# Four reordered instructions per step of a graph network's edge passes: variance, product, scaling and count products

## The chip, the cores and the metric

One of the eight cores of a Trainium2 chip runs the whole program. The metric is the device time of one execution in microseconds (us); lower is better. The engines are TensorE (PE in the profile), VectorE (DVE), ScalarE (ACT), GpSimd (POOL) and the DMA queues, of which SyncE (SP) issues most.

## What is computed

The reference applies four graph layers to 3125 nodes of 64 features and 103125 edges (sorted by target), each followed by a residual and a layer norm: a two-layer graph attention network, a two-layer transformer convolution, a point transformer, and two rounds of degree-normalised averaging. The first three gather a row per edge and take a softmax over the edges of each target. The point transformer also needs a small network of each edge's three coordinates, which depends on nothing else:

```
d = gelu(layer_norm(x @ Wd1 + bd1, g1, b1))
d = gelu(layer_norm(d @ Wd2 + bd2, g2, b2))
logits = w1[target] - w2[source] + d      # softmax over the edges of a target
out = segment_sum(a * (w3[source] + d), target)
x = layer_norm(x + out)
```

The last layer is `emb_1 = segment_sum(h[row] * norm, col)`, twice.

## The kernel before

The edges lie in two streams of 52224 (the second one reversed), one on each half of the 128 partitions, and a pass walks 102 steps of 512 edges per stream. There are five such passes, in this order: gat1, gat2 (attention), tc1, tc2 (transformer convolution) and pt (point transformer). Two last passes, gc1 and gc2, replace the sums of the fourth layer by products with a dense matrix of edge counts.

In every step c of the five passes:

- GpSimd gathers the 8 x 128 source rows of a step (L557), up to three steps ahead: a buffer is free again when TensorE has turned its rows (`values_turned`). SyncE loads the indices (L505), the flags and the target rows (L524, L528), each behind a wait for an earlier step.
- TensorE, in its order in `step` (L638): score (tc only), `turn_back(c-2, 1)`, `turn_sources(c+1)` (waits for the gathered rows), `turn_targets(c+2)`, `turn_back(c-1, 0)`. `turn_back` (L631 to L635) turns one half of the finished sums back for the store.
- VectorE (L710): combine with the target's term (L721), spread the targets (L707), weigh (L768), running maximum (L742), denominators (L776), difference (L749), numerators (L782) and, in gat, the kept maximum (L760).
- ScalarE (L827): `evacuate(c-2, 1)` with the issue of the store (L818, L824), `exponentiate(c)` (L801 to L808), `evacuate(c-1, 0)`.

Every engine works through its queue in the order written; an instruction that waits on a semaphore holds all behind it.

The two gat passes also carry the point transformer's network, one layer m of 512 edges in most steps (none in the odd steps below 7). It uses one PSUM bank, so its operations form a chain. In step c: TensorE's product (L303, `mlp_product`) waits for the scaling of the layer before, ScalarE keeps it and squares it (L311, L315, end of its step c), TensorE sums the squares in step c+1 (L320, `mlp_variance`), ScalarE takes the root ahead of its exponentials (L324, L326, `mlp_root`), VectorE scales (L331, `mlp_scale`) in step c+1, and the next product may run. At the end of ScalarE's steps with c divisible by 3 comes a batch of three GELUs between two table loads (L335 to L345, `mlp_gelus`).

The three other passes carry the counting of edges for gc1 and gc2, two slots per step: VectorE builds one-hot rows (L460, L462, f16), TensorE multiplies them (L474, `count_product`), VectorE adds the product to a running block (L485, `count_add`), SyncE stores finished blocks (L496). Slot (c, -1) is added by VectorE after the difference of step c and slot (c, -2) after the weighing; the one-hot rows of a slot wait for the product two slots earlier.

Of the kernel before, what the change touches and what calls it, by code (L numbers as in the profile page):

```python
# [41 lines left out]
COUNTED = ["tc1", "tc2", "pt"]  # L42
# [43 lines left out]
def build(nc, a):  # L86
# [25 lines left out]
    with ctx:  # L112
# [142 lines left out]
        first = parts(scratch[2])  # L255
# [210 lines left out]
        def count_product(pe, kind, it, c, k):  # L466

            if not started(kind, it, c, k):
                return
            m, r = slot(kind, it, c, k), (2 * c + k) % 2  # L470
            pe.wait_ge(sem("window_hots"), m + 1)
            need(pe, "window_added", m)
            for h in range(2):
                last = pe.matmul(pC[:, 0:COLS], low[r][:, h, :], high[r][:, h, :], start=h == 0, stop=h == 1)  # L474
            last.then_inc(sem("window_products"), 1)
# [89 lines left out]
        def pass_pe(pe, kind):  # L565
# [50 lines left out]
            def turn_back(it, c, k):  # L616

                s = c % U
                n = count(kind, it, c)
                pe.wait_ge(sem("denominated"), n)  # L620
                pe.wait_ge(sem("numerated"), n)
                if gat:
                    pe.wait_ge(sem("topped"), n)
                need(pe, "evacuated", 2 * n - 2 + k)
                out = pN[:, :].rearrange("p (j c h f) -> p j c h f", j=2, c=2, h=2)
                for i in range(2):
                    j = 2 * k + i
                    part = den[s][:, T * j:T * j + T]
                    if gat:

                        pe.matmul(out[:, i, :, 1, :], part, even, start=True, stop=False)  # L631
                        pe.matmul(out[:, i, :, 1, :], M[s][:, T * j:T * j + T], odd, start=False, stop=True)  # L632
                    else:
                        pe.transpose(out[:, i, :, 1, :], part, ident)  # L634
                    last = pe.transpose(out[:, i, :, 0, :], num[s][:, T * j:T * j + T], ident)  # L635
                last.then_inc(sem("turned_back"), 1)

            def step(it, c, first, last):  # L638
                if kind in ("tc1", "tc2"):
                    score(it, c)  # L640
                if not (isinstance(it, int) and B * it + c < 2):
                    turn_back(it, c - 2, 1)
                if not last:
                    turn_sources(it, c + 1)
                if kind in COUNTED:
                    count_product(pe, kind, it, c, -1)
                if c + 2 < G:
                    turn_targets(it, c + 2)
                if gat and mlp_here(it, c - 1):
                    mlp_variance(pe, kind, it, c - 1)  # L650
                if gat and mlp_here(it, c):
                    mlp_product(pe, kind, it, c)
                if not first:
                    turn_back(it, c - 1, 0)
                if kind in COUNTED:
                    count_product(pe, kind, it, c, 0)

            turn_targets(0, 0)
            turn_sources(0, 0)
# [37 lines left out]
        def pass_dve(dve, kind):  # L697
# [12 lines left out]
            def step(it, c, first, last):  # L710
# [33 lines left out]
                if not first:  # L744
# [3 lines left out]
                need(dve, "rectified", 2 * (n - 1))  # L748
                dve.tensor_tensor(dl[:, :], logit[:, :], Nx[s][:, 0:W], ALU.subtract) \  # L749
                    .then_inc(sem("differences"), 1)  # L750
                if gat and mlp_here(it, c - 1):
                    mlp_scale(dve, kind, it, c - 1)
                if kind in COUNTED:
                    count_add(dve, kind, it, c, -1)
                    count_build(dve, kind, it, c, 1)
# [2 lines left out]
                if gat:  # L758
                    need(dve, "turned_back", 2 * (n - U))
                    dve.tensor_tensor(M[s][:, :], logit[:, :], Nx[s][:, 0:W], ALU.max).then_inc(sem("topped"), 1)  # L760

            def weigh(it, c):
                s = c % U
# [902 lines left out]
```

## Time and profile before

| | |
|---|---|
| Time before, median of 3 runs (lowest to highest) | 6871.5 us (6868.29 to 6872.67) |
| The profiled execution: its own time | 6874.77 us |
| Its span, first to last instruction | 6872.9 us |
| Busy: PE, DVE, ACT, POOL | 67%, 72%, 40%, 61% |
| gat1 and gat2: VectorE's first to last combine | 1242.3 us and 1241.9 us |
| tc1, tc2, pt: the same | 1039.7, 1054.8 and 1057.5 us |

The profile counts an engine as busy while it executes, not while it waits. A line of the waits names the instruction that waited, whose work released it, the total and the number of waits. In a timeline, a bracket is the idle time of the engine just before the instruction and what ended it. TensorE's clock is granted at one of two levels, 1.2 or 2.4 GHz; the profile gives it as a share of the higher one.

### The profile page before, as it was taken

What the parts mean: (1) busy time and instruction counts of PE and PEld (TensorE: products, weight loads), DVE (VectorE), ACT (ScalarE), POOL (GpSimd) and SP (SyncE); (2) the same over time, 40 slices, a digit from 0 to 9 for tenths busy, and PEclk for the clock granted to TensorE, in tenths of its full rate; (3) what the DMA queues carried; (4) which work ended last, traced back from release to release, by engine and by line L of the source; (5) the groups of instructions that cost most, each with busy time, mean ns of one, the idle gap of its engine ahead of it and who ended that gap; (6) DMA issues with size and microseconds to landing.
All of it is one profiled execution on the core that took longest, in us unless ns stands there. A gap on an engine that the chain in (4) does not pass through costs nothing. (4 is left out here: it accounts for less than half of the span.)

```text
span 6872.9 us, 96129 instructions
## 1 busy us (share of the span) xinstructions
PE 4581.5 (67%) x20660; PEld 3108.1 (45%) x20660; DVE 4946.6 (72%) x8350; ACT 2763.5 (40%) x4598; POOL 4186.7 (61%) x4380
## 2 busy tenths in 40 slices
PE   1666666645666666447777756777775577777588
PEld 1454554524454554324444433444443455555355
DVE  4666666655666666659998975999886589889711
ACT  0566656544656566423333322333332233333200
POOL 3756656637666666357777757777765577777500
PEclk9777777766777777669999987999997688888799
DMA  6555555525555555347776755777664577777665
GB/s 211 147 136 139 135 136 139 139 68 131 139 137 136 137 140 137 86 94 179 179 181 173 181 134 137 179 181 180 173 166 110 125 187 189 188 186 190 171 228 208
DMA packets 1543539, 1067.47 MB, mean 155 GB/s; under 512 B 746802, under 2 KB 1360184, under 8 KB 1543344
## 3 DMA queue, kind: packets, MB, share of 16 engines
q1 hardware_dynamic: 846236, 486.00, 26.3%
q0 software_dynamic: 140192, 282.81, 18.3%
q10 hardware_dynamic: 556916, 296.64, 14.6%
q14 instruction: 144, 1.18, 0.1%
q8 instruction: 51, 0.84, 0.1%
HBM read 686.65 MB, written 463.12 MB: 167 GB/s over the span
## 5 line engine op out<-in xcount | busy, mean ns | idle before, releaser
L557 POOL DMA_INDIRECT rows<-table,ix x4080 | 3897.1, 955 | 1750.9 <-issue 1227.9
L818 ACT ACTIVATE rows<-ps 128x512 f32<-128x512 f32 x1020 | 608.9, 597 | 1053.5 <-PE ps L635 1039.1
L634 PE MATMUL ps<-cst,den 128*128 128x128 f32 x1224 | 385.8, 334 | 834.0 <-DVE num L782 740.2
L583 PEld LDWEIGHTS ps<-cst,rows 128*128 128x128 f32 x4896 | 673.1, 205 | 454.9 <-issue 454.9
L801 ACT ACTIVATE arg<-dl 128x512 f32<-128x512 f32 x510 | 318.0, 624 | 1315.4 <-DVE dl L749 1024.2
L707 DVE TENSOR_TENSOR_SCAN ex<-fl,ex,ps 128x512 f32<-128x512 bf16 x510 | 647.3, 1269 | 217.3 <-PE ps L592 217.3
L331 DVE TENSOR_TENSOR scratch<-scratch,ps 128x512 f32<-128x512 f32 x204 | 140.3, 688 | 837.8 <-ACT ps L326 837.5
L583 PE MATMUL ps<-cst,rows 128*128 128x128 f32 x4896 | 742.8, 297 | 0.0
L634 PEld LDWEIGHTS ps<-cst,den 128*128 128x128 f32 x1224 | 197.0, 161 | 1046.5 <-issue 920.4
L635 PE MATMUL ps<-cst,num 128*128 128x128 f32 x2040 | 663.5, 336 | 0.0
L782 DVE TENSOR_TENSOR_SCAN num<-ps,num,pv 128x512 f32<-128x512 f32 x510 | 649.9, 1274 | 0.0
L742 DVE TENSOR_TENSOR_SCAN Nx<-ps,Nx,fl 128x512 f32<-128x512 f32 x510 | 649.2, 1273 | 0.4 <-PE ps L614 0.4
L776 DVE TENSOR_TENSOR_SCAN den<-ps,den,wt 128x512 f32<-128x512 f32 x510 | 640.4, 1256 | 0.0
L631 PE MATMUL ps<-cst,den 128*128 128x128 f32 x1632 | 489.7, 396 | 184.0 <-ACT rows L818 155.0
L485 DVE SCALAR_TENSOR_TENSOR M<-M,same,ps 128x400 f32<-128x400 f32 x610 | 382.6, 627 | 291.1 <-PE ps L474 238.8
L631 PEld LDWEIGHTS ps<-cst,den 128*128 128x128 f32 x1632 | 369.8, 275 | 472.7 <-issue 308.9
L808 ACT ACTIVATE ps<-arg 128x512 f32<-128x512 f32 x510 | 306.9, 602 | 531.6 <-DVE num L782 526.1
L576 PE MATMUL ps<-ea,we 64*128 64x512 f32 x816 | 469.7, 656 | 0.0
L592 PE MATMUL ps<-cst,xd 128*128 128x128 f32 x2040 | 335.8, 292 | 166.5 <-DMA ea<-in_ea 67.8
L632 PE MATMUL ps<-cst,M 128*128 128x128 f32 x1632 | 439.8, 364 | 0.0
L303 PE MATMUL ps<-h1T,wd 7*128 7x512 f32 x204 | 171.1, 931 | 340.4 <-DVE scratch L331 340.4
L635 PEld LDWEIGHTS ps<-cst,num 128*128 128x128 f32 x2040 | 364.2, 179 | 45.0 <-issue 34.1
(266 smaller groups left out, 8246.9 us busy)
## 6 DMA issues: line engine op xcount, KB each, us to landing
ends<-rows ACTq DMA_DIRECT2D x1020, 256.0 KB
fl<-flags SPq DMA_DIRECT2D x1020, 128.0 KB
xd<-spread SPq DMA_DIRECT2D x1020, 128.0 KB
counts<-M SPq DMA_DIRECT2D x610, 200.0 KB
rows<-table,ix POOLq DMA_INDIRECT x4080
TT<-counts SPq DMA_DIRECT2D x12, 3200.0 KB, 10.9
rows<-counts SPq DMA_DIRECT2D x12, 3200.0 KB, 11.2
spread<-arg SPq DMA_DIRECT2D x51, 512.0 KB, 10.8
```

The source lines that it names most:

```text
L557: pool.indirect_dma_start(out=Gt[s][:, j, h, :], out_offset=None, in_=table[:, :], in_offset=on_axis0(ix[s][:, k:k + 1])) \
L576: pe.matmul(out[:, :], edge[0:ek, :], ea[s][0:ek, :], start=True, stop=False)
L583: last = pe.matmul(cols, rows, ident, start=False, stop=(j == J - 1))
L631: pe.matmul(out[:, i, :, 1, :], part, even, start=True, stop=False)
L632: pe.matmul(out[:, i, :, 1, :], M[s][:, T * j:T * j + T], odd, start=False, stop=True)
L634: pe.transpose(out[:, i, :, 1, :], part, ident)
L635: last = pe.transpose(out[:, i, :, 0, :], num[s][:, T * j:T * j + T], ident)
L707: dve.tensor_tensor_scan(ex[s][:, :], fl[s][:, 0:W], pX[:, :], ex[s - 1][:, W - 1:W], ALU.mult, ALU.add).then_inc(sem("spread_out"), 1)
L742: dve.tensor_tensor_scan(Nx[s][:, 1:W + 1], logit[:, :], fl[s][:, W:2 * W], Nx[s - 1][:, W:W + 1], ALU.max, ALU.add).then_inc(sem("maxima" ...
L776: dve.tensor_tensor_scan(den[s][:, :], decay[:, :], wt[:, :], den[s - 1][:, W - 1:W], ALU.mult, ALU.add).then_inc(sem("denominated"), 1)
L782: dve.tensor_tensor_scan(num[s][:, :], decay[:, :], pv[:, :], num[s - 1][:, W - 1:W], ALU.mult, ALU.add).then_inc(sem("numerated"), 1)
L818: act.activation(O[s][:, :, 2 * k:2 * k + 2, :], pN[:, :].rearrange("p (j c f) -> p c j f", j=2, c=2), ACT.Copy) \
```

## The change

Within a step the same instructions are issued, in another order. On TensorE, in the passes that count, `count_product(c, -1)` goes ahead of `turn_sources` and `count_product(c, 0)` ahead of `turn_back(c-1, 0)`. In the gat passes `mlp_variance(c-1)` goes ahead of `turn_sources`, and `mlp_product(c)` goes behind `turn_back(c-1, 0)`, to the end of the step. On VectorE `mlp_scale(c-1)` goes from behind the difference to the end of the step, behind numerators and kept maximum. The waits travel with their instructions; none is added or taken away.

```diff
                 if not (isinstance(it, int) and B * it + c < 2):
                     turn_back(it, c - 2, 1)
+                if kind in COUNTED:
+                    count_product(pe, kind, it, c, -1)
+                if gat and mlp_here(it, c - 1):
+                    mlp_variance(pe, kind, it, c - 1)
                 if not last:
                     turn_sources(it, c + 1)
-                if kind in COUNTED:
-                    count_product(pe, kind, it, c, -1)
                 if c + 2 < G:
                     turn_targets(it, c + 2)
-                if gat and mlp_here(it, c - 1):
-                    mlp_variance(pe, kind, it, c - 1)
+                if kind in COUNTED:
+                    count_product(pe, kind, it, c, 0)
+                if not first:
+                    turn_back(it, c - 1, 0)
                 if gat and mlp_here(it, c):
                     mlp_product(pe, kind, it, c)
-                if not first:
-                    turn_back(it, c - 1, 0)
-                if kind in COUNTED:
-                    count_product(pe, kind, it, c, 0)
...
                 dve.tensor_tensor(dl[:, :], logit[:, :], Nx[s][:, 0:W], ALU.subtract) \
                     .then_inc(sem("differences"), 1)
-                if gat and mlp_here(it, c - 1):
-                    mlp_scale(dve, kind, it, c - 1)
...
                     dve.tensor_tensor(M[s][:, :], logit[:, :], Nx[s][:, 0:W], ALU.max).then_inc(sem("topped"), 1)
+                    if mlp_here(it, c - 1):
+                        mlp_scale(dve, kind, it, c - 1)
```

## Rows read from the trace of the kernel before

**Rows 1.** Part 1 of the page: busy time, share of the span, instructions.

```profile
PE 4581.5 (67%) x20660; PEld 3108.1 (45%) x20660; DVE 4946.6 (72%) x8350; ACT 2763.5 (40%) x4598; POOL 4186.7 (61%) x4380
```

**Rows 2.** Stretches of gat1, tc1, pt: busy PE, PEld, DVE, ACT, POOL; clock, DMA.

```profile
300.00:1400.00 1100.00, 750.95 (x3161) 552.77 (x3160) 739.91 (x966) 665.40 (x1025) 675.53 (x706) 0.73 0.54 138
...
3050.00:4050.00 1000.00, 743.69 (x3686) 465.15 (x3686) 916.83 (x1748) 347.26 (x584) 739.93 (x778) 0.98 0.72 179
...
5450.00:6450.00 1000.00, 727.67 (x3439) 503.45 (x3438) 898.38 (x1713) 340.71 (x572) 725.62 (x765) 0.83 0.72 189
```

**Rows 3.** Line L721 in gat1, gat2, tc1, tc2, pt: durations, first and last start.

```profile
L721 DVE TENSOR_TENSOR sr<-ps,ex x102: 676/680/692, 181.7 to 1424.0; 128x512 f32<-128x512 f32 x102
...
L721 DVE TENSOR_TENSOR sr<-ps,ex x102: 679/682/692, 1585.0 to 2826.9; 128x512 f32<-128x512 f32 x102
...
L721 DVE TENSOR_TENSOR sr<-ps,ex x102: 656/661/692, 3032.1 to 4071.8; 128x512 f32<-128x512 f32 x102
...
L721 DVE TENSOR_TENSOR sr<-ps,ex x102: 654/660/691, 4193.9 to 5248.7; 128x512 f32<-128x512 f32 x102
...
L721 DVE TENSOR_TENSOR ps<-ps,ex x102: 665/670/699, 5415.3 to 6472.8; 128x512 f32<-128x512 f32 x102
```

**Rows 4.** Waits of the whole run: total us, times, longest.

```profile
DVE scratch L331 <- ACT ps L326: 837.5, 202, 8.8
...
POOL rows L557 <- DMA ix<-in_src_g: 520.0, 172, 7.4
...
ACT msq L324 <- PE ps L320: 303.2, 138, 6.4
...
DVE M L485 <- PE ps L474: 238.8, 264, 6.7
```

**Rows 5.** Timeline of gat1, a step with a GELU batch: start, duration, instruction.

```profile
810.35 0.68 DVE L721 TENSOR_TENSOR sr<-ps,ex 128x512 f32<-128x512 f32 x1
...
811.94 0.68 ACT L311 ACTIVATE scratch<-ps,pv 128x512 f32<-128x512 f32 x1
...
815.17 0.94 POOL L557 DMA_INDIRECT rows<-table,ix  x1 [0.30 <-issue]
...
818.14 0.60 ACT L818 ACTIVATE rows<-ps 128x512 f32<-128x512 f32 x1
...
821.23 0.69 DVE L331 TENSOR_TENSOR scratch<-scratch,ps 128x512 f32<-128x512 f32 x1 [4.82 <-ACT ps L326]
...
822.06 2.04 PE L303 MATMUL ps<-h1T,wd 7*128 7x512 f32 x2 [6.33 <-DVE scratch L331]
...
823.61 0.68 DVE L721 TENSOR_TENSOR sr<-ps,ex 128x512 f32<-128x512 f32 x1
...
826.66 0.60 ACT L818 ACTIVATE rows<-ps 128x512 f32<-128x512 f32 x1 [2.91 <-PE ps L635]
```

**Rows 6.** The same timeline, end of the step before: product and turn back.

```profile
808.80 1.10 PE L303 MATMUL ps<-scratch,wd 128*128 128x512 f32 x2 [2.22 <-DVE scratch L331]
...
810.04 0.48 PE L631 MATMUL ps<-cst,den 128*128 128x128 f32 x2
...
811.45 0.60 ACT L818 ACTIVATE rows<-ps 128x512 f32<-128x512 f32 x1 [0.96 <-PE ps L635]
```

**Rows 7.** Timeline of one step of tc1.

```profile
3308.24 0.66 DVE L721 TENSOR_TENSOR sr<-ps,ex 128x512 f32<-128x512 f32 x1
...
3310.59 0.62 DVE L485 SCALAR_TENSOR_TENSOR M<-M,same,ps 128x400 f32<-128x400 f32 x1
...
3314.02 1.21 PE L583 MATMUL ps<-cst,rows 128*128 128x128 f32 x8
...
3315.71 0.63 DVE L485 SCALAR_TENSOR_TENSOR M<-M,same,ps 128x400 f32<-128x400 f32 x1 [0.54 <-PE ps L474]
...
3317.02 1.03 POOL L557 DMA_INDIRECT rows<-table,ix  x1 [0.30 <-issue]
...
3318.34 0.66 DVE L721 TENSOR_TENSOR sr<-ps,ex 128x512 f32<-128x512 f32 x1
```

## The prediction

> **What bounds the kernel now.** Read the page's busy shares first: no engine is above 72% [rows 1], so nothing is saturated over the whole run and the question is which wait ends last in each pass. Next, the busy times by stretch [rows 2]. In gat1 every engine is idle about a third of the time or more (PE 751, DVE 740, ACT 665, POOL 676 us of 1100): a chain of waits, not an engine, sets the step. In tc1 VectorE is busy 917 and in pt 898 of 1000 us, and POOL issues 778 and 765 gathers. A gather in full flow is 0.94 us and 0.30 us of issue, so 1.25 us with rounding [rows 5]; 778 of them fill 972 us of 1000. So the counting passes are close to what GpSimd can issue. In gat1, 706 gathers x 1.25 = 882 of 1100 us: it has room.
>
> Then the first and last combine of each pass [rows 3], each over 101 steps: (1424.0 - 181.7) / 101 = 12.30 us a step in gat1, 12.30 in gat2, 10.29 in tc1, 10.44 in tc2, 10.47 in pt. GpSimd's own floor is 8 x 1.25 = 10.0 us. These five numbers hold most of the argument: 2.3 us a step above the floor in the two gat passes, 0.3 to 0.5 in the other three.
>
> Last, the waits [rows 4]. VectorE loses 837.5 us in 202 waits of L331 for ScalarE's root: 4.1 us for each of the 204 layers. GpSimd loses 520.0 us waiting for indices, which is the same slack seen from its side. In a timeline of gat1 the chain can be followed [rows 5, 6]: the step from 810.35 to 823.61 is 13.26 us, of which VectorE stands 4.82 us before the scaling. What remains, 13.26 - 4.82 = 8.44 us, is VectorE's work in a step. While it stands there, the numerators and the kept maximum wait behind the scaling in its queue, and `turn_back(c-1, 0)` on TensorE stands behind a product that also waits for the scaling (6.33 us idle ahead of L303).
>
> **The change part by part, gat passes.** Nothing is added or removed; four things move.
>
> (1) The scaling goes behind numerators and maximum. These cost 823.61 - 821.23 - about 0.6 for the scaling = 1.8 us of VectorE [rows 5], and now run while the root is being made. The scaling falls due 8.44 - 0.6 = 7.8 us after the step's start instead of some 6.0. Behind it in VectorE's queue now stands the next combine, so a root that is later still costs its full lateness, as before.
>
> (2) The product goes behind `turn_back(c-1, 0)`, which no longer waits for the scaling. The turn back takes 811.45 - 810.04 = 1.4 us at the full clock, 826.66 - (822.06 + 2.04) = 2.5 us at the half one [rows 5, 6]; it now fits under the scaling. Who waits for the later product: ScalarE's L311, which is last in its step, and, behind it in TensorE's queue, `turn_back(c-1, 1)`, which needs an evacuation (0.60 us) that runs beside the product.
>
> (3) The variance goes ahead of the turned rows, so the root no longer waits for them. ScalarE waited 303.2 us for L320, in 138 of 204 layers [rows 4]; in the other third it had the GELU batch and came late by itself, and there this move gives nothing. The price: `turn_sources` now stands behind the variance, which waits for the squares. Those take two passes like L311's 0.68 after the product, and the product starts at the new step's beginning; with a variance of the product's size and 1.2 us for eight turned blocks (as L583 in [rows 7]) rows are turned 0.2 + 1.1 + 1.4 + 1.1 + 1.2 = 5.0 us into the step at full clock and some 8 at half, and the step lasts 8.4 or more: covered, at half clock barely.
>
> What is late next? From the start of L311 to the scaling a GELU step takes 821.23 - 811.94 = 9.29 us [rows 5], and all of it is ScalarE's own queue (squares, batch, evacuation, store issue, root), so the reordering leaves it. The product ends 1.3 us (full clock, 1.10 and a handover) to 3.1 us after the step starts (rows turned late or half clock, 2.04) [rows 5, 6], so the scaling comes at 10.6 to 12.4 us, 2.8 to 4.6 late; that step takes 11.2 to 13.0. In a step without a batch the part after the squares is evacuation to scaling, 821.23 - 818.14 = 3.1, behind 1.4 to 2.5 of turn back: 4.5 to 5.6 after L311, so the scaling is ready at 5.8 to 8.7 against due at 7.8, and the step takes 8.4 to 9.3. Three steps sum to 28.0 at best and 31.6 at worst: 9.3 to 10.5 a step. GpSimd's 10.0 is then above the lower end and becomes the bound; the spare of the two light steps pays for the batch, not always fully. I take **10.4 us**, with ends 10.0 and 10.7: near the upper half, since TensorE's clock stood at 0.73 here [rows 2] and rows that arrive late leave gaps again.
>
> TensorE can carry that: 751 us busy in 1100 / 12.49 = 88 steps is 8.5 us a step at 0.73, under 10.4 [rows 2].
>
> How many steps gain: the first eight already ran at the floor. The 6-step pattern of the rest averages 12.49 us (the whole pass has 1242.3 us; eight steps at 10.0 leave 1162 for 93). So (12.49 - 10.4) x 93 = 194 us a pass, **389 for two**; at the ends 463 and 333.
>
> **The counting passes.** Count product (c, -1) stood behind `turn_sources`; VectorE waited 0.54 us for it in the step shown [rows 7] and 238.8 us in 264 waits in all [rows 4]. It now runs as soon as the addition of slot (c, -2) is done, at 3310.59 + 0.62, 3.0 us into the step, and the sum it feeds is wanted at 3315.2: hidden. It delays the turned rows by about 1 us (0.5 of waiting, 0.5 of itself); these ended at 3315.2 in a step that ended at 3318.3 [rows 7], so that is covered at full clock, and shows as a wait of the next combine or spread at half clock. Product (c, 0) goes into the gap in which TensorE waited for the numerators. VectorE's loop falls from 10.10 to 10.10 - 0.54 = 9.56 us, and GpSimd takes over at 10.0 or a little more. So of 238.8 us not all can be had: down to 10.1 a step it is 101 x (0.19 + 0.34 + 0.37) = 91 us. Low end: nothing, or a loss of about 30 us if half-clock stretches cost 1 us more in ten steps of each pass. I take two thirds, **60 us**.
>
> A gather beside the f16 one-hot builds took 1.03 us instead of 0.94 [rows 5, 7], so GpSimd's counting step is 8 x 1.25 + 0.09 = 10.1 rather than 10.0; that is why the line above stops at 10.1. The Trainium skill, page "SBUF — State Buffer", section "Who interferes with whom", says that such compares on VectorE can hold the port pair GpSimd needs for writing descriptors, and that whoever comes second blocks. The trace agrees in kind, with 0.09 us; by the rule in its strict form a gather could be pushed back by a whole build at each of the eight builds of a step, and nothing would be left of the 60 us.
>
> **Sum.** 389 + 60 = 449. Against the profiled execution's own time, 6874.8 (span 6872.9 plus 1.9 around it), this gives 6426; that execution lies 3.3 us above the median of the runs, which makes 6422. Predicted: **6425 us**, -6.5%.
>
> **Rivals.**
>
> A. The batch isn't absorbed. Each third step takes 13.0 and the light ones are held to 10.0 by the gathers, so (13.0 + 2 x 10.0) / 3 = 11.0: (12.49 - 11.0) x 93 x 2 = 277, and 30 from the counting passes: 6565. For it: the 9.29 us of ScalarE is untouched. Against: GpSimd is three buffers ahead, so a late step can be caught up at 8.4.
>
> B. All passes at GpSimd's floor: 463 + 91 = 554, 6318. For it: the first eight gat steps run there now. Against: the clock and the batch.
>
> C. Slower. TensorE falls to the half clock for good in gat, because its waits now lie together ahead of the gathered rows. 8.5 us at 0.73 becomes 8.5 x 0.73 / 0.5 = 12.4 us a step, and with an evacuation of 0.6 in series 13.0: (13.0 - 12.49) x 186 = 95 us, with nothing from the counting passes 6970. It decides from a mean clock of about 0.55 down. Against: tc1 has 0.98 and pt 0.83 with about the same busy share per step [rows 2]; a TensorE that is busy throughout its step wouldn't be held at half.
>
> D. The change doesn't do what it says: the scaling isn't late because of TensorE's order but because of ScalarE's queue in every step. Then the root comes as before, only numerators and maximum slip ahead, and `turn_back` with the product gives the time back: within 0.2%, 6870. Against: 138 waits of L324 for the variance.
>
> **Chances.** The forecast (6370 to 6490) 0.55, A 0.22, B 0.13, C 0.05, D 0.05. The range runs from near B to beyond A: 6335 to 6600; C, D and the outer half of B are left out. 0.2% (14 us) is about what a measurement of this kernel can tell from no change. Faster: 0.55 + 0.22 + 0.13 = 0.90; same 0.05; slower 0.05.
>
> **What would show it.** Right: the mean step of gat1 and gat2 (first to last L721) is 10.2 to 10.7; L331's wait falls from 837 us to under 250 and remains in the batch steps only; L324 hardly waits for L320; GpSimd's waits for indices shrink; TensorE begins to wait for gathered rows at L581; L485's wait for L474 goes below 30 us and counting steps come to 10.1 to 10.3. Wrong: a gat step near 11 or more with L331 still waiting in light steps (then the clock or ScalarE's chain, A), L721 waiting for L581 (turned rows behind the variance), or counting steps that don't move although L485 no longer waits.

## The result, and the profile after

The changed kernel takes 6310.96 us (median of 4 runs, 6305.93 to 6314.67) against 6872.09 us before: a ratio of 0.9182, 95% interval 0.9166 to 0.9198. That is 561 us less. The forecast was 6425 us with a range from 6335 to 6600: the direction was right and the gain was sized too small, by 114 us; the time lies 24 us under the range.

The first line to read is the one of the busy shares, as in [rows 1]. Part 1 of the page, changed kernel:

```profile
PE 4474.7 (71%) x20660; PEld 2909.5 (46%) x20660; DVE 4915.0 (78%) x8350; ACT 2744.9 (44%) x4598; POOL 4176.8 (66%) x4380
```

The counts of instructions are those of before. VectorE's, ScalarE's and GpSimd's busy times are within 1% of before too; TensorE's fell by 107 us, and its mean granted clock went from 0.810 to 0.840 of the higher level. The gain is idle time that went away. Where it went away, the combine tells, as in [rows 3]. Line L721 of the changed kernel, one answer for each of gat1, gat2, tc1, tc2, pt; the columns are minimum, median and maximum in ns, then the first and the last start:

```profile
L721 DVE TENSOR_TENSOR sr<-ps,ex x102: 675/683/692, 182.9 to 1198.9; 128x512 f32<-128x512 f32 x102
...
L721 DVE TENSOR_TENSOR sr<-ps,ex x102: 674/683/692, 1360.0 to 2376.2; 128x512 f32<-128x512 f32 x102
...
L721 DVE TENSOR_TENSOR sr<-ps,ex x102: 652/657/691, 2581.3 to 3591.5; 128x512 f32<-128x512 f32 x102
...
L721 DVE TENSOR_TENSOR sr<-ps,ex x102: 652/658/692, 3712.4 to 4727.5; 128x512 f32<-128x512 f32 x102
...
L721 DVE TENSOR_TENSOR ps<-ps,ex x102: 664/667/698, 4893.4 to 5906.6; 128x512 f32<-128x512 f32 x102
```

| pass | first to last combine before | after | a step before | a step after | gain |
|---|---|---|---|---|---|
| gat1 | 1242.3 | 1016.0 | 12.30 | 10.06 | 226.3 |
| gat2 | 1241.9 | 1016.2 | 12.30 | 10.06 | 225.7 |
| tc1 | 1039.7 | 1010.2 | 10.29 | 10.00 | 29.5 |
| tc2 | 1054.8 | 1015.1 | 10.44 | 10.05 | 39.7 |
| pt | 1057.5 | 1013.2 | 10.47 | 10.03 | 44.3 |

The five passes give 565.5 us, of 566.8 by which the span became shorter (6872.9 to 6306.1). Nothing outside of them changed. All five now run at one and the same step, 10.0 to 10.06 us. Five passes that do different work and take the same time point to something that they share. The busy times by stretch, as in [rows 2], name it; gat1, tc1 and pt of the changed kernel, columns as there:

```profile
300.00:1150.00 850.00, 611.00 (x3020) 436.30 (x3019) 706.99 (x923) 628.88 (x980) 645.19 (x673) 0.85 0.66 170
2600.00:3580.00 980.00, 824.91 (x3717) 482.84 (x3715) 913.26 (x1761) 349.56 (x587) 740.56 (x780) 0.92 0.73 184
4910.00:5890.00 980.00, 723.57 (x3504) 488.91 (x3502) 910.51 (x1755) 349.44 (x587) 736.21 (x777) 0.84 0.74 197
```

GpSimd issues 673 gathers in 850 us in gat1: 1.26 us each. In tc1 it is 980 / 780 = 1.26 us and in pt 980 / 777 = 1.26. Eight of them are 10.1 us, about the step. GpSimd is shown as busy only 645 of 850 us, 76%, because the 0.30 us between two gathers count as issue, not as work; a share of 76% is a full engine here.

The waits of the whole run, changed kernel, that answer to [rows 4], and three that grew (total us, times, longest):

```profile
DVE ex L707 <- PE ps L592: 332.0, 100, 45.0
...
PE ps L581 <- DMA rows<-table,ix: 301.0, 125, 5.8
DVE scratch L331 <- ACT ps L326: 298.5, 82, 8.8
...
ACT msq L324 <- PE ps L320: 152.8, 123, 2.2
...
DVE M L485 <- DMA counts<-M: 121.7, 102, 4.4
...
POOL rows L557 <- DMA ix<-in_src_g: 38.5, 89, 2.4
```

VectorE's wait for the root fell from 837.5 to 298.5 us and from 202 layers to 82. GpSimd's wait for indices fell from 520.0 to 38.5 us: it has no slack left. In its place TensorE waits 301.0 us for gathered rows (12.4 before). VectorE's wait of L485 for L474, 238.8 us before, is gone from the list. Two others grew: the spread (L707) waits 332.0 us for turned targets in 100 waits, 217.3 in 11 before, and L485 waits 121.7 us for the store of its block, 44.5 before.

The timeline of gat1, changed kernel, shows one GELU step (701.11 to 712.37, 11.26 us) and the light step behind it (to 720.72, 8.35 us). It answers to [rows 5, 6]:

```profile
701.11 0.68 DVE L721 TENSOR_TENSOR sr<-ps,ex 128x512 f32<-128x512 f32 x1
...
701.41 1.02 PE L303 MATMUL ps<-scratch,wd 128*128 128x512 f32 x2
...
702.48 0.69 ACT L311 ACTIVATE scratch<-ps,pv 128x512 f32<-128x512 f32 x1 [0.26 <-PE ps L303]
...
708.96 1.44 PE L581 MATMUL ps<-cst,rows 128*128 128x128 f32 x8 [3.96 <-DMA rows<-table,ix]
...
711.77 0.69 DVE L331 TENSOR_TENSOR scratch<-scratch,ps 128x512 f32<-128x512 f32 x1 [2.81 <-ACT ps L326]
...
712.37 0.68 DVE L721 TENSOR_TENSOR sr<-ps,ex 128x512 f32<-128x512 f32 x1
...
718.13 1.23 PE L581 MATMUL ps<-cst,rows 128*128 128x128 f32 x8 [1.15 <-DMA rows<-table,ix]
...
720.12 0.68 DVE L331 TENSOR_TENSOR scratch<-scratch,ps 128x512 f32<-128x512 f32 x1
...
720.72 0.68 DVE L721 TENSOR_TENSOR sr<-ps,ex 128x512 f32<-128x512 f32 x1
```

In the GELU step the product ends 1.3 us after the combine, and L311 to L331 is 711.77 - 702.48 = 9.29 us, to the hundredth what it was before. VectorE loses 2.81 us there, and nothing ahead of L331 in the light step. Ahead of L581 TensorE waits for rows in both. So the loop of the network still sets single steps, and the gathers set the mean.

### The profile page after: what moved, and what is told of

It reads as the page before. It is cut to its first block and busy times, and to the rows that moved or that the text cites. A ratio compares the mean times of both kernels' runs of the same rounds, so it can differ in the third digit from the quotient of the medians.

```text
span 6306.1 us, 96129 instructions
## 1 busy us (share of the span) xinstructions
PE 4474.7 (71%) x20660; PEld 2909.5 (46%) x20660; DVE 4915.0 (78%) x8350; ACT 2744.9 (44%) x4598; POOL 4176.8 (66%) x4380
## 5 line engine op out<-in xcount | busy, mean ns | idle before, releaser
L557 POOL DMA_INDIRECT rows<-table,ix x4080 | 3887.3, 953 | 1261.9 <-issue 1218.7
L583 PEld LDWEIGHTS ps<-cst,rows 128*128 128x128 f32 x4896 | 742.4, 224 | 492.3 <-issue 492.3
L707 DVE TENSOR_TENSOR_SCAN ex<-fl,ex,ps 128x512 f32<-128x512 bf16 x510 | 647.1, 1269 | 334.3 <-PE ps L592 332.0
L583 PE MATMUL ps<-cst,rows 128*128 128x128 f32 x4896 | 818.8, 318 | 0.0
L635 PE MATMUL ps<-cst,num 128*128 128x128 f32 x2040 | 566.4, 293 | 0.0
L634 PE MATMUL ps<-cst,den 128*128 128x128 f32 x1224 | 340.8, 303 | 274.8 <-DVE num L782 172.8
L576 PE MATMUL ps<-ea,we 64*128 64x512 f32 x816 | 509.8, 708 | 24.4 <-DMA rows<-table,ix 24.1
L631 PE MATMUL ps<-cst,den 128*128 128x128 f32 x1632 | 403.0, 335 | 170.8 <-ACT rows L818 122.5
L581 PE MATMUL ps<-cst,rows 128*128 128x128 f32 x1632 | 294.3, 335 | 308.7 <-DMA rows<-table,ix 301.0
L592 PE MATMUL ps<-cst,xd 128*128 128x128 f32 x2040 | 360.1, 306 | 168.2 <-DMA ea<-in_ea 67.6
L485 DVE SCALAR_TENSOR_TENSOR M<-M,same,ps 128x400 f32<-128x400 f32 x610 | 377.8, 619 | 121.9 <-DMA counts<-M 121.7
L631 PEld LDWEIGHTS ps<-cst,den 128*128 128x128 f32 x1632 | 299.9, 229 | 372.3 <-ACT rows L818 232.2
L581 PEld LDWEIGHTS ps<-cst,rows 128*128 128x128 f32 x1632 | 253.2, 213 | 469.3 <-DMA rows<-table,ix 286.9
L634 PEld LDWEIGHTS ps<-cst,den 128*128 128x128 f32 x1224 | 179.3, 146 | 533.5 <-issue 324.2
L474 PE MATMUL ps<-sl,low 128*128 128x400 f16 x610 | 175.7, 374 | 299.4 <-DVE M L485 298.0
L331 DVE TENSOR_TENSOR scratch<-scratch,ps 128x512 f32<-128x512 f32 x204 | 139.1, 682 | 299.9 <-ACT ps L326 298.5
## 6 DMA issues: line engine op xcount, KB each, us to landing
rows<-counts SPq DMA_DIRECT2D x12, 3200.0 KB, 11.2
```

Source lines behind the costliest of these rows:

```text
L557: pool.indirect_dma_start(out=Gt[s][:, j, h, :], out_offset=None, in_=table[:, :], in_offset=on_axis0(ix[s][:, k:k + 1])) \
L576: pe.matmul(out[:, :], edge[0:ek, :], ea[s][0:ek, :], start=True, stop=False)
L581: last = pe.transpose(cols, rows, ident)
L583: last = pe.matmul(cols, rows, ident, start=False, stop=(j == J - 1))
L707: dve.tensor_tensor_scan(ex[s][:, :], fl[s][:, 0:W], pX[:, :], ex[s - 1][:, W - 1:W], ALU.mult, ALU.add).then_inc(sem("spread_out"), 1)
```

## The experiments

The theory after the result had three parts: (a) the gat gain comes from the product, the scaling and the turn back, which held each other up in a loop; (b) the counting gain comes from the two count products; (c) all passes now stand at the floor of GpSimd's gathers. Ratios are to the kernel before, with the 95% interval; "a step" is the mean of a pass as in the table above, from one profiled execution. The runs were made in several sets, each on another chip and with the kernel before beside it, so a difference of some 25 us between sets says nothing (the changed kernel itself gave 6310.96 and, in another set, 6286.38). The diffs are cut: where a block is shown only in its new place, the same lines go from the old one.

### The two halves of the change

The gat moves alone:

```diff
+                if gat and mlp_here(it, c - 1):
+                    mlp_variance(pe, kind, it, c - 1)
                 if not last:
                     turn_sources(it, c + 1)
...
+                if gat and mlp_here(it, c):
+                    mlp_product(pe, kind, it, c)
                 if kind in COUNTED:
                     count_product(pe, kind, it, c, 0)
...
+                    if mlp_here(it, c - 1):
+                        mlp_scale(dve, kind, it, c - 1)
```

> The three moves of the gat passes alone (variance ahead of the turned rows, product last, scaling last); the counting passes stay as in the kernel before. Theory (the gathers are the floor): gat1 and gat2 come to the 10.06 us a step of the changed kernel, 226 us less each, and tc1, tc2 and pt keep 1040, 1055 and 1058 us: 6872 - 452 = 6420. Rival (the parts share a cause, such as the clock or the DMA load): the counting passes get faster or slower too, and the sum of this run's gain and that of the counts alone differs from 561 by more than 20 us.

Measured: 6400.3 us, 0.9319 (0.9281 to 0.9358); a step of 10.04 and 10.10 us in gat1 and gat2, and of 10.31, 10.39 and 10.35 in the counting passes.

The count products alone:

```diff
+                if kind in COUNTED:
+                    count_product(pe, kind, it, c, -1)
                 if not last:
                     turn_sources(it, c + 1)
...
+                if kind in COUNTED:
+                    count_product(pe, kind, it, c, 0)
                 if not first:
                     turn_back(it, c - 1, 0)
```

> The two count products alone, ahead of turned rows and turn back; the gat passes stay as before. Theory: the three counting passes come to some 10.03 us a step, 30 + 40 + 44 = 114 us less: 6758. By the prediction on record they would stop at 10.1 us, held by the gathers beside f16 builds, with two thirds of 91 us: 6811. Rival (the gain needs the gat passes): under 20 us.

Measured: 6754.5 us, 0.9825 (0.9793 to 0.9858); 12.35 and 12.30 us in gat, 9.99 in each counting pass. The gains are 471 and 117 us. Their sum, 588, is 27 us more than both together gave, so by the 20 us that the first expectation set, the rival is not excluded by the sum alone. It lies within what the runs of before spread in that set (6852 to 6898), and the passes tell more. With the gat moves alone the three counting passes took 3136 us together, against 3152 before; in the other runs below that leave their order and their gathers alone they took 3132 to 3173. With the count products alone the gat passes took 4.6 and 0.8 us more than before. Each half acts in its own passes, as far as this spread can tell.

### Which of the three gat moves does it

The variance alone:

```diff
+                if gat and mlp_here(it, c - 1):
+                    mlp_variance(pe, kind, it, c - 1)
                 if not last:
                     turn_sources(it, c + 1)
...
-                if gat and mlp_here(it, c - 1):
-                    mlp_variance(pe, kind, it, c - 1)
```

> The variance alone goes ahead of the turned rows; product and scaling stay. Theory: the light steps lose the wait of the root for turned rows and targets (1.7 us at full clock, 2.9 at half), the steps with a GELU batch lose nothing: 136 x 1.7 to 2.2 = 230 to 300 us less, 6570 to 6640. Rival (the product's wait holds the chain whatever the variance does): within 30 us of 6872.

Measured: 6659.0 us, 0.9687 (0.9647 to 0.9727), 11.27 and 11.38 us a gat step: a gain of 212 us, a little under the least that was expected. Scaling and product last, with the variance left where it was:

```diff
-                if gat and mlp_here(it, c):
-                    mlp_product(pe, kind, it, c)
                 if not first:
                     turn_back(it, c - 1, 0)
+                if gat and mlp_here(it, c):
+                    mlp_product(pe, kind, it, c)
...
+                    if mlp_here(it, c - 1):
+                        mlp_scale(dve, kind, it, c - 1)
```

> Scaling last on VectorE and product last on TensorE, the variance still behind the turned rows. Theory (both together take the turn back and the numerators off the chain; the variance's wait for rows is only latency, which the gathers' three buffers can lead by): near the gat floor, 6420 to 6480. Rival (the root's wait for the variance, 303 us in all, is the main term): it keeps most of that wait, 6600 or more.

Measured: 6414.7 us, 0.9331 (0.9291 to 0.9371), 10.06 and 10.08 us a gat step. All three moves gave 6400.3 in the same set (6394 to 6428), and the two gat passes took 2033 us here and 2034 there. So with the other two in place the variance's move is worth nothing that these runs can tell, though alone it is worth 212 us. The waits of this kernel show that its place still matters to ScalarE:

```profile
DVE scratch L331 <- ACT ps L326: 381.0, 154, 8.8
ACT msq L324 <- PE ps L320: 355.3, 151, 6.9
```

ScalarE waits 355.3 us for the variance here against 152.8 in the changed kernel, and the pass takes the same time. If the gathers set that time, the wait lies under them; the runs with seven gathers below test this.

Scaling alone, and product alone (each the part of the diff above that bears its name):

```diff
+                    if mlp_here(it, c - 1):
+                        mlp_scale(dve, kind, it, c - 1)
```

> The scaling alone goes last on VectorE; on TensorE nothing moves. Theory (the loop is scaling, product, turn back, evacuation, turn back, turned rows, variance, root, and the numerators aren't on it, since the turn back stands behind the product anyway): within 40 us of 6872. Rival (the 1.8 us of numerators and maximum behind the scaling are paid in each of 204 steps): 6872 - 363 = 6509.

Measured: 6900.4 us, 1.0053 (1.0026 to 1.0081): 23 us slower.

```diff
-                if gat and mlp_here(it, c):
-                    mlp_product(pe, kind, it, c)
                 if not first:
                     turn_back(it, c - 1, 0)
+                if gat and mlp_here(it, c):
+                    mlp_product(pe, kind, it, c)
```

> The product alone goes last on TensorE; the scaling stays ahead of numerators and maximum. Theory (the turn back still waits for the numerators, which still stand behind the scaling, and the product now runs between two turn backs): within 60 us of 6872, rather above. Rival (the product's place is the main term, as both with the scaling gave 457 us): at least 200 us less.

Measured: 7012.0 us, 1.0219 (1.0160 to 1.0277), 12.93 and 12.89 us a gat step: 135 us slower, more than twice what was thought possible. Two moves that cost 23 and 135 us singly gain 456 together. The timelines tell why. With the scaling alone moved (gat1):

```profile
747.55 1.27 DVE L782 TENSOR_TENSOR_SCAN num<-ps,num,pv 128x512 f32<-128x512 f32 x1
...
753.82 0.69 DVE L331 TENSOR_TENSOR scratch<-scratch,ps 128x512 f32<-128x512 f32 x1 [4.42 <-ACT ps L326]
...
754.65 2.04 PE L303 MATMUL ps<-h1T,wd 7*128 7x512 f32 x2 [6.33 <-DVE scratch L331]
...
756.62 0.50 PEld L631 LDWEIGHTS ps<-cst,den 128*128 128x128 f32 x2 [1.50 <-issue]
```

The numerators begin at 747.55, 6.3 us ahead of the scaling: VectorE's side is cured. But on TensorE the turn back at 756.62 still stands behind the product, and so still comes after the scaling. With the product alone moved (gat1):

```profile
759.93 0.69 DVE L331 TENSOR_TENSOR scratch<-scratch,ps 128x512 f32<-128x512 f32 x1 [4.16 <-ACT ps L326]
...
760.54 1.28 DVE L782 TENSOR_TENSOR_SCAN num<-ps,num,pv 128x512 f32<-128x512 f32 x1
...
762.01 0.48 PE L631 MATMUL ps<-cst,den 128*128 128x128 f32 x2 [3.47 <-issue]
...
763.22 1.02 PE L303 MATMUL ps<-scratch,wd 128*128 128x512 f32 x2
```

Now TensorE's queue is cured and VectorE's is not: the turn back wants the numerators, and these stand behind the scaling. The product, which needs only the scaling, waits for the turn back as well and starts 763.22 - 759.93 = 3.3 us after the scaling began, where it was 0.83 us before [rows 5]. The path scaling, turn back goes through VectorE's queue and through TensorE's; cutting one leaves the other.

If so, the scaling's move should free nothing on top of the variance either, as long as the product stands ahead of the turn back. Variance and scaling moved, product left:

```diff
+                if gat and mlp_here(it, c - 1):
+                    mlp_variance(pe, kind, it, c - 1)
                 if not last:
                     turn_sources(it, c + 1)
...
+                    if mlp_here(it, c - 1):
+                        mlp_scale(dve, kind, it, c - 1)
```

> Variance ahead and scaling last, the product stays ahead of the turn back. Theory (while the product stands ahead of the turn back, the turn back waits for the scaling, and moving the scaling behind the numerators frees nothing): as with the variance alone, 6640 to 6690. Rival (the scaling's place gives its own 1.8 us a step once the root is early): 6500 or less.

Measured: 6638.5 us, 0.9659 (0.9631 to 0.9687), beside 0.9687 (0.9647 to 0.9727) for the variance alone: no difference that the intervals tell (11.19 and 11.22 us a gat step, beside 11.27 and 11.38). Without the product's move the scaling's frees next to nothing.

### Which count product does it

Only the product of slot (c, -1) moved ahead of `turn_sources`:

```diff
+                if kind in COUNTED:
+                    count_product(pe, kind, it, c, -1)
                 if not last:
                     turn_sources(it, c + 1)
```

> Count product (c, -1) alone goes ahead of the turned rows; (c, 0) stays behind the turn back; gat as before. Theory (one loop: numerators, turn back, product (c, 0), score, turn back, turned rows, product (c, -1), addition; taking either product out of it frees the 0.54 us that VectorE waits): nearly all of the 117 us of both, 6755 to 6790. Rival (each product is worth its own half): 6815.

Measured: 6753.7 us, 0.9827 (0.9798 to 0.9855), counting steps of 10.04, 10.04 and 9.97 us: the whole gain of both. Only the product of slot (c, 0) moved ahead of `turn_back`:

```diff
+                if kind in COUNTED:
+                    count_product(pe, kind, it, c, 0)
                 if not first:
                     turn_back(it, c - 1, 0)
```

> Count product (c, 0) alone goes ahead of the turn back; (c, -1) stays behind the turned rows. Theory (the same loop is shortened by the 0.5 us of this product, just the wait of 0.54): most of the 117 us, less where TensorE is at half clock and the turned rows are long: 6760 to 6810. Rival (VectorE waits only for (c, -1), so the other one's place is nothing): within 20 us of 6872.

Measured: 6878.8 us, 1.0029 (1.0012 to 1.0046). The thought that either would do fell; the rival, no change, was right for the sum, with if anything a small loss. TensorE's timeline of this kernel in tc1 shows why:

```profile
3311.40 1.21 PE L583 MATMUL ps<-cst,rows 128*128 128x128 f32 x8
3312.44 0.50 PE L474 MATMUL ps<-sl,low 128*128 128x400 f16 x2
3312.78 0.60 PE L592 MATMUL ps<-cst,xd 128*128 128x128 f32 x4
3313.87 0.50 PE L474 MATMUL ps<-dc,low 128*128 128x400 f16 x2 [0.49 <-DVE M L485]
3316.14 0.32 PE L634 MATMUL ps<-cst,den 128*128 128x128 f32 x1 [1.78 <-DVE num L782]
```

Product (c, -1), the first of the two L474, still comes after the turned rows, and so does VectorE's addition of it; product (c, 0) waits for that addition, and the turn back that it went ahead of was not late anyway (it waits 1.78 us for the numerators). VectorE still waits 270.4 us for L474, where it waited 238.8 before. The same stretch of the changed kernel has product (c, -1) ahead of the rows:

```profile
3004.07 0.51 PE L474 MATMUL ps<-sl,low 128*128 128x400 f16 x2 [0.56 <-DVE M L485]
3004.51 1.12 PE L576 MATMUL ps<-ea,we 64*128 64x512 f32 x2
3005.56 1.21 PE L583 MATMUL ps<-cst,rows 128*128 128x128 f32 x8
```

The sum hides parts that differ: tc1 and tc2 took 7 and 20 us less than before (10.22 and 10.25 us a step), pt 29 us more (10.76). In pt VectorE's wait for L474 grew from 78.2 to 129.2 us and GpSimd's for turned rows from 1.2 to 34.1; why there and not in tc was not followed.

### Is the floor the gathers

Every step from the fourth of each pass on issues seven gathers instead of eight, and the counts that SyncE and TensorE wait for are lowered to match; the block of rows that is left out stays as it was. In the kernel before:

```diff
                         k = h * J + j
+                        if k == 7 and (c >= U or not isinstance(it, int)):
+                            continue
```

> The kernel before with seven gathers a step, as in the run beside it. Theory (its gat steps are set by the chain through the root, its counting steps by the product behind the turned rows): gat stays at 12.3, counting steps lose no more than their delays, 6872 to 6830. Rival (GpSimd bounds the kernel before too): 510 x 1.25 = 637 us less in all, or 380 in the counting passes alone.

Measured: 6864.8 us, 0.9986 (0.9968 to 1.0004): nothing, and GpSimd's wait for indices grew from 520.0 to 1172.3 us. The kernel before was not bound by its gathers. The same edit in the changed kernel:

> The changed kernel with seven gathers a step instead of eight from the fourth step of a pass on (a block of rows stays stale); everything else runs. Theory (the gathers are the bound of every step): the floor falls to 8.75 us, the step until the next bound: gat to 9.3 (one step of 11.26 with a batch and two of 8.35), counting passes to 9.4 to 9.56, 202 x 0.7 + 303 x 0.55 = 308 us less, about 6000. Rival (a chain in the kernel sets the 10.06, as in the prediction's 10.4, and the likeness to the floor is chance): within 50 us of 6311.

Measured: 6133.2 us, 0.8938 (0.8903 to 0.8973). The combines of gat1 and tc1 in this kernel (L727 is the combine here):

```profile
L727 DVE TENSOR_TENSOR sr<-ps,ex x102: 677/683/691, 182.5 to 1127.1; 128x512 f32<-128x512 f32 x102
...
L727 DVE TENSOR_TENSOR sr<-ps,ex x102: 653/657/691, 2438.3 to 3432.1; 128x512 f32<-128x512 f32 x102
```

With the floor lowered to 8.8 us, gat1 takes 944.6 / 101 = 9.35 us a step (gat2 9.36): that is the network's own loop, and in gat the changed kernel was bound by its gathers. The counting passes missed the expectation (9.4 to 9.56): 993.8 / 101 = 9.84 in tc1, 9.89 and 9.99 in tc2 and pt, which is 16, 16 and 5 us less per pass. Two executions of the changed kernel differ by 3 to 4 us in each of these passes. So tc1 and tc2 stood only just on the gathers, and for pt it isn't shown: its own loop is as long as the floor. That loop is mostly VectorE's work. In tc1 it is busy 929.22 of 980 us (2450 to 3430), which is 9.33 of the 9.84 us; waits for turned targets (29.4 us in the pass) and for the store of the counts (24.3) are nearly all of the rest. So less came off than was expected: some 180 us, where some 310 had been thought possible.

The variance put back behind the turned rows and targets, with seven gathers:

```diff
-                if gat and mlp_here(it, c - 1):
-                    mlp_variance(pe, kind, it, c - 1)
                 if not last:
                     turn_sources(it, c + 1)
                 if c + 2 < G:
                     turn_targets(it, c + 2)
+                if gat and mlp_here(it, c - 1):
+                    mlp_variance(pe, kind, it, c - 1)
```

> The changed kernel with seven gathers a step and the variance behind the turned rows again; a block of rows stays stale. With eight gathers the variance's place was worth nothing, which the gathers' floor may have hidden. Theory (after its product ScalarE has an evacuation and a store issue to do anyway, 1.74 us, and the scaling falls due late): within 60 us of the 6133 with the variance ahead. Rival (only the floor hid it; turned rows and targets add 1.7 us at full clock and 2.9 at half to the root): 0.8 us a gat step or more, 6290 and above.

Measured: 6215.7 us, 0.9044 (0.9017 to 0.9070), 9.85 and 9.88 us a gat step. The variance's place is worth 0.5 us a step of the network's loop, more than expected and less than the rival had; with eight gathers this is hidden.

What the counting loop at 9.9 us is made of: with seven gathers, `turn_targets` ahead of `turn_sources` in the passes that count:

```diff
+                if not gat and c + 2 < G:
+                    turn_targets(it, c + 2)
                 if not last:
                     turn_sources(it, c + 1)
-                if c + 2 < G:
+                if gat and c + 2 < G:
                     turn_targets(it, c + 2)
```

> The changed kernel with seven gathers a step and, in the counting passes, the targets' turn ahead of the turned rows; a block of rows stays stale. Theory (at half clock the turned rows are long and VectorE's spread waits for the targets behind them, which is what keeps the counting passes at 9.9 with seven gathers): 9.6 us a step, 303 x 0.3 = 90 us less than 6133, 6040. Rival (the loop is held by VectorE's own 9.3 us and the waits for the stores of the counts): within 25 us of 6133.

Measured: 6081.7 us, 0.8856 (0.8817 to 0.8896): 9.61, 9.66 and 9.90 us in tc1, tc2 and pt, 52 us less than without, between the theory (90) and the rival (25). VectorE's spread, whose wait for targets fell from 278.3 to 214.6 us, was a part of that loop.

### Less to gather

Last, versions that might beat the changed kernel. The changed kernel again, for comparison on the same chip:

> The changed kernel itself, as the yardstick for the two runs beside it: 6311.

Measured: 6286.4 us, 0.9153 (0.9124 to 0.9182). In gat2, tc1, tc2 and pt the second stream's four gathers of the first two steps fetch only padding; here they are not issued:

The waits for the gathers are lowered to match.

```diff
+        def padded(kind, c):
+
+            return kind != "gat1" and c % U < 2
...
                 for h in range(2):
+                    if h and padded(kind, c) and isinstance(it, int) and c < U:
+                        continue
```

> The changed kernel without the four gathers of the second stream in steps 0 and 1 of gat2, tc1, tc2 and pt: those 1024 edges are padding, and their rows go into no node. Theory (the gathers are the bound from the first step to the last): 4 x 8 x 1.25 = 40 us less, 6271. Rival (in the first steps the spread targets or the start of the chain are late anyway, and the later steps have no room): within 10 us of 6311.

Measured: 6315.4 us, 0.9197 (0.9166 to 0.9228): 29 us slower than the changed kernel beside it, where the theory had 40 less and the rival no more than 10 either way. The combines of tc1, first this kernel's (L731):

```profile
L731 DVE TENSOR_TENSOR sr<-ps,ex x102: 652/658/691, 2560.9 to 3611.8; 128x512 f32<-128x512 f32 x102
```

and the changed kernel's beside it:

```profile
L721 DVE TENSOR_TENSOR sr<-ps,ex x102: 653/658/692, 2574.7 to 3582.2; 128x512 f32<-128x512 f32 x102
```

The pass begins 14 us earlier and takes 43 us longer, 10.41 us a step. With targets first as well:

> As e13, with the targets' turn ahead of the turned rows in the counting passes. Theory (the gathers' floor hides the targets' place): as e13, 6271 within 10 us. Rival (late steps at half clock still cost the floor some): 20 us or more below e13.

Measured: 6308.0 us, 0.9187 (0.9157 to 0.9217), tc1 again 10.37 us. With eight gathers the order of the targets gives no more than the runs of the two spread (6307 to 6322 and 6303 to 6313), and tc1's loss stays. VectorE's wait of the count block for its store is longer in the first of the two (154.4 us against 103.2 in the changed kernel), most of it in tc1 (58.3 against 21.8), where GpSimd's wait for indices is longer too (37.6 against 4.2). Whether these are cause or sign was not settled. No version that does all of the work beat the changed kernel.

## Why the prediction was wrong in its size

**What bounds it.** Right: gat was set by a chain of waits and not by an engine (seven gathers gave nothing before), and the counting passes were near GpSimd's floor. All passes went to about that floor of 8 x 1.25 = 10.0 us, though pt would stand there by its own loop too. The sentence "the first eight already ran at the floor" reads an average: these steps of gat1 took 7.75 to 14.71 us, 80.4 together, and take 76.1 after the change.

**Parts (1) and (2), scaling and product.** The mechanism was right: numerators and turn back had stood behind the scaling in two queues. But the prediction wrote of them as two parts, and they are one: +23 and +135 us singly, -456 together. That the turn back "now fits under the scaling" holds in the timelines only when both are moved.

**Part (3), the variance.** The 303.2 us of ScalarE's wait for L320 were read as a separate gain. It is one only where the loop sets the step: 212 us alone, 0.5 us a step with seven gathers, and nothing that shows beside the other two moves. The price that was feared, turned rows behind the variance, came to little: the combine waits 47.7 us for L581, in 30 steps.

**The step that failed: the choice inside the range of the gat chain.** The prediction had "28.0 at best and 31.6 at worst: 9.3 to 10.5 a step" and took "10.4 us, with ends 10.0 and 10.7: near the upper half, since TensorE's clock stood at 0.73 here [rows 2] and rows that arrive late leave gaps again". The two passes measured 10.06. The chain's own step is 9.35 us, measured with seven gathers: the lower end. In the GELU step shown the product ends 1.3 us after the combine, as the lower end had it, and the clock did not stay where it stood: 0.85 in gat1 after, 0.73 before (0.72 with the product alone moved, 0.86 with product and scaling, both from 300 to 1150 us). A clock that was low while TensorE waited in a loop was carried over to a kernel without that loop; how much of the 1.05 us between 10.4 and 9.35 is the clock's was not measured apart. With a chain of 9.35 below it, gat runs at the gathers' own pace: eight at the 1.26 us measured above are 10.1, and late rows add nothing that shows. The gain is 452 us instead of 389, near the end that was worked out as 463.

**The second: "GpSimd's counting step is 8 x 1.25 + 0.09 = 10.1 rather than 10.0".** It measured 10.00 to 10.05. The 0.09 came from one gather of 1.03 us beside one of 0.94 [rows 5, 7]. Take all 796 gathers of tc1 between its first and last combine. In the kernel before, the 451 that ran beside no one-hot build took 0.943 us on average and 0.953 at most, the 345 that ran beside one 0.966: some 0.08 us a step. In the changed kernel it is 521 of 0.944 and 275 of 0.961: some 0.05 us a step. The means of whole passes hide it: 740.56 / 780 = 0.949 us in tc1 and 645.19 / 673 = 0.959 in gat1, where no build runs. A single long gather is found in either, the longest of all in gat1. The changed kernel's line L557 in tc1, and in gat1:

```profile
L557 POOL DMA_INDIRECT rows<-table,ix x816: 940/944/1081, 2555.8 to 3581.3; - x164
...
L557 POOL DMA_INDIRECT rows<-table,ix x802: 940/944/1503, 179.3 to 1191.3; - x161
```

For gat1 has a disturber of its own. VectorE's copy L735 (one column, SBUF to SBUF, 0.14 us) carries the running maximum from step to step. Of the 802 gathers of that line, the 701 beside no such copy took 0.944 us on average and 0.961 at most. Of the 101 beside one, 31 took over 1.00, and each of the 31 ended 0.15 to 0.16 us after the copy did. The longest of them:

```profile
582.43 1.50 POOL L557 DMA_INDIRECT rows<-table,ix  x1 [0.30 <-issue]
...
583.63 0.14 DVE L735 COPY Nx<-Nx 128x1 f32<-128x1 f32 x1
```

The 101 took 1.064 us on average; 101 x 0.12 = 12 us a gat pass, of the engine that bounds it, is an estimate of what the copy costs. In tc1 it has a part too: of the 275 gathers beside a build, the 73 that also ran beside the copy took 1.003 us, the other 202 took 0.946. In the kernel before, where the builds fall at other times, those beside a build alone took 0.960. All this is read from times; no run moved a build or the copy. So the sentence that the trace agrees in kind with the Trainium skill, page "SBUF — State Buffer", section "Who interferes with whom", stands, though it was read off one instruction. By that page of the Trainium skill, such builds on VectorE can hold back GpSimd's writing of descriptors. The trace agrees, with 0.02 us a gather beside a build on average, and not with a whole build each time.

Taking "two thirds" of 91 for clock losses cost another 31 us: the counting passes gave 113.5 us instead of 60. The clock did fall in tc1, from 0.98 to 0.92, and the price that was named did show, as the longer waits of the spread; under the gathers it cost little: with the targets first nothing that shows comes off at eight gathers a step, and 52 us at seven. All of the gain is the product of slot (c, -1), whose reasoning was right; that of slot (c, 0), told as going into a gap, adds up to none of its own.

**A third, without effect on the time.** "VectorE's loop falls from 10.10 to 10.10 - 0.54 = 9.56 us" took the wait of 0.54 off and put no new wait into the sum. With seven gathers the loop took 9.84 to 9.99. The floor hid this only just: the loop lies 0.2 us a step or less below it.

**Rivals.** B, all passes at GpSimd's floor, gave 6318 and was true but for 7 us; it had 0.13. In that there is some luck: its gat part was 11 us too large and its counting part 22 too small. Its own grounds against it, "the clock and the batch", were the two that failed: the clock rose in gat, and the batch's 11.26 us are caught up by light steps of 8.35. A needed gat steps of 11.0 us, C steps of 13.0 and a clock of about 0.55; neither came. D had its ground for it in ScalarE's queue, which does hold 9.29 us as before, but only in the steps with a batch.

**What was to show it.** As foreseen: GpSimd's waits for indices shrink, L581 begins to wait for rows, L485 no longer waits for L474. Not as foreseen: gat steps of 10.06 us (10.2 to 10.7 was given) and counting steps of 10.00 to 10.05 (10.1 to 10.3); L331 still waits 298.5 us (under 250 was given) in 82 steps, and L324 waits for L320 in 123 layers, though at most 2.2 us; and L485 waits for the store of its block. In gat these waits lie under the gathers, since seven gathers bring the step to 9.35 us with the network's waits still there.

## What to carry to other kernels

When an instruction stands late because of two queues, moving it in one of them shows nothing or a loss; look for the second queue before the first move is dropped. When a chain falls below a shared floor, forecast the floor plus a few hundredths rather than a point between chain and floor, and don't carry the clock of the waiting kernel over to one that no longer waits. Take an instruction's price from all of its executions in a stretch, those beside the suspected disturbance against those beside none. Two single instructions overstate it, and the means of two stretches can hide it, as each stretch may have a disturber of its own.

## What the hardware showed that was not expected

TensorE's granted clock went up in gat1, 0.73 to 0.85, with busy time per step falling from 8.5 us (751 us in 88 steps) to 611 / 84.5 = 7.2 us (850 us of 10.06 us each); in tc1, which also became faster, it went down from 0.98 to 0.92, and TensorE's busy time per step rose from 743.69 / 97.2 = 7.7 to 824.91 / 98 = 8.4 us. Pt stayed at 0.83 and 0.84. The other runs sort this (mean granted clock of whole passes, first to last combine). In gat it was 0.71 to 0.73 in the kernels with steps of 12.3 to 12.9 us, 0.76 to 0.77 in the two with 11.2 to 11.4, and 0.82 to 0.86 in those with 10.1 and less. In tc1 it was 0.96 to 0.98 wherever product (c, -1) stands behind the turned rows, also with (c, 0) alone moved (0.96). It was 0.92 to 0.93 wherever (c, -1) stands ahead of them and all gathers run, also with it alone moved (0.93). So the place of that one product goes with tc1's lower clock; by what way was not tried. The time hardly showed it, as TensorE's work in tc1 lies under the gathers at either figure.
